# A segment softmax made tile by tile: sixteen edge tiles on the partitions, run sums by a matmul, and a stage that joins runs across tiles

**Profile.** One profiled execution on the slowest core, in us unless ns is written; L12 is line 12 of the kernel. 1 busy time (PEld: TensorE's weight loads), 2 busy tenths in 40 slices (PEclk: granted clock), 3 DMA queues, 4 the chain that ended last, 5 costly groups with the idle time before them and its releaser, 6 DMA issues. The chain is left out here.

```text
span 12411.2 us, 231519 instructions
## 1 busy us (share of the span) xinstructions
PE 8255.1 (67%) x43525; PEld 6069.9 (49%) x43525; DVE 7391.8 (60%) x19758; ACT 3809.7 (31%) x8650; POOL 8932.8 (72%) x7813
## 2 busy tenths in 40 slices
PE   0389999987655555555307999999999933333334
PEld 0256666655555555555305666666666622333333
DVE  3433333344555555555586999999999972222224
ACT  3122222221333333333203555555555501111111
POOL 2377777762688888888607888888888737777776
PEclk9999999995677777777658999999999955555555
DMA  5267777750577777777754666666666514555554
GB/s 226 63 178 207 212 209 208 209 139 19 123 142 140 140 143 142 140 141 143 138 144 137 167 167 167 167 166 167 167 168 167 149 47 125 130 129 129 129 129 124
DMA packets 2399712, 1842.19 MB, mean 148 GB/s; under 512 B 458290, under 2 KB 2102507, under 8 KB 2399068
## 3 DMA queue, kind: packets, MB, share of 16 engines
q1 hardware_dynamic: 1819878, 1246.40, 36.2%
q0 software_dynamic: 399616, 461.34, 20.6%
q10 hardware_dynamic: 180144, 133.66, 3.7%
HBM read 1314.36 MB, written 529.39 MB: 149 GB/s over the span
## 5 line engine op out<-in xcount | busy, mean ns | idle before, releaser
L1191 POOL DMA_INDIRECT added<-e_py,e_to x1568 | 2458.3, 1568 | 497.2 <-issue 381.3
L1501 POOL DMA_INDIRECT e_got<-by_node,e_idx x1568 | 1923.9, 1227 | 446.4 <-issue 374.4
L1812 POOL DMA_INDIRECT e_got<-by_node,e_idx x1568 | 1480.0, 944 | 633.7 <-issue 456.9
L709 POOL DMA_INDIRECT e_got<-by_node,e_idx x1568 | 1493.6, 953 | 489.1 <-issue 425.9
L1331 PE MATMUL e_pY<-e_mx,e_eq 128*128 128x130 f32 x3136 | 655.7, 373 | 1321.7 <-DVE e_mx L1268 1321.1
L1864 PE MATMUL e_pC<-ident,e_got 128*128 128x128 f32 x1568 | 435.6, 433 | 1337.9 <-DMA e_got<-by_node,e_idx 1336.3
L1331 PEld LDWEIGHTS e_pY<-e_mx,e_eq 128*128 128x128 f32 x3136 | 568.2, 271 | 1376.1 <-issue 723.0
L1864 PEld LDWEIGHTS e_pC<-ident,e_got 128*128 128x128 f32 x1568 | 280.5, 217 | 1492.8 <-issue 1294.2
L1832 DVE TENSOR_TENSOR_SCAN e_scan<-e_keep,e_scan,e_pC 128x512 f32<-128x512 bf16 x391 | 500.3, 1280 | 736.3 <-PE e_pT L1872 735.4
L1321 PE MATMUL e_pX<-e_win,e_oh 128*128 128x130 f32 x3136 | 819.9, 353 | 21.2 <-DVE e_low L1215 21.2
L1849 ACT COPY e_row<-e_pT 128x512 f32<-128x512 f32 x392 | 229.8, 586 | 1823.9 <-PE e_pT L1872 1822.5
(11 more groups left out here) (266 smaller groups left out, 23848.1 us busy)
## 6 DMA issues: line engine op xcount, KB each, us to landing
edge_rows<-e_row SPq DMA_DIRECT2D x784, 256.0 KB, 2.5
e_rel<-rank_in_window SPq DMA_DIRECT2D x588, 256.0 KB
e_win<-by_rank SPq DMA_DIRECT2D x2352, 64.0 KB
edge_rows<-e_row SPq DMA_DIRECT2D x392, 272.0 KB
e_new<-new_run SPq DMA_DIRECT2D x392, 256.0 KB
e_srow<-src_float SPq DMA_DIRECT2D x196, 512.0 KB
e_ea<-w_padded SPq DMA_DIRECT2D x196, 512.0 KB, 4.3
e_win<-by_rank SPq DMA_DIRECT2D x1176, 65.0 KB
```

What stands on the lines that cost most here:

```text
L709: pool.indirect_dma_start(out=got[b][:, j, :], out_offset=None, in_=plain, in_offset=bass.IndirectOffsetOnAxis(ap=idx[b][:, j:j + 1], axis ...
L1191: pool.indirect_dma_start(out=k.ADD[b % SETS * TPG + j], out_offset=bass.IndirectOffsetOnAxis(ap=to[b][:, j:j + 1], axis=0), in_=py[b][:, ...
L1501: pool.indirect_dma_start(out=got[b][:, j, :], out_offset=None, in_=plain, in_offset=bass.IndirectOffsetOnAxis(ap=idx[b][:, j:j + 1], axis ...
L1812: pool.indirect_dma_start(out=got[b][:, j, :], out_offset=None, in_=plain, in_offset=bass.IndirectOffsetOnAxis(ap=idx[b][:, j:j + 1], axis ...
```

**Timings so far.**

| | before |
|---|---|
| time, median of 3 runs | 12405.44 us (12399.88 to 12409.87) |
| profiled execution: time | 12413.34 us |
| profiled execution: span of the core | 12411.2 us |
| granted TensorE clock, mean of the span | 0.794 |
| busy share of the span: PE, DVE, ACT, POOL | 67%, 60%, 31%, 72% |

**Task.**

```python
msg_src = node_input @ w_src + b_src
msg_dst = node_input @ w_dst
message = msg_src[edge_src] + msg_dst[edge_dst]
rad_w = _radial_mlp(edge_scalars, fc_w1, fc_b1, fc_w2, fc_b2, fc_w3, fc_b3)   # 32 -> 64 -> 64 -> 128, silu
message = message * edge_attr * rad_w
message = message @ w_sep + b_sep
msg_h = message.reshape(n_edges, H, AH + VH)
alpha = _smooth_leaky_relu(msg_h[:, :, :AH])
value = msg_h[:, :, AH:]
score = jnp.einsum('ehk,ahk->eh', alpha, alpha_dot)
att = _segment_softmax(score, edge_dst, n_nodes)[..., None]
out = jax.ops.segment_sum(value * att, edge_dst, num_segments=n_nodes)
```

**Modification.** The pipeline of `layer2_edges` takes eight groups per turn of its loop instead of four. The scores of four groups, sixteen tiles x 8 heads, are packed on the 128 partitions of one 128x128 tile by matmuls into four blocks of 32 partitions. Two scans of 128 elements, one forwards and one backwards, give each edge its run's maximum within its tile; no scan goes across tiles. Weights `p` and maxima `high` are transposed back, so that an edge lies on a partition; the values are made in that layout too, are multiplied by the weights, and a matmul with a one-hot matrix of run ends (`ends`, from the new `end_col`) sums every run of a tile into its last row. The rows grow from 136 to 144 values (8 maxima more). GpSimd's two elementwise operations go, the gathered rows are added by a transpose instead of a matmul with the identity, and `setup_edges` and `setup_nodes` make `end_col`, the chain of tiles and the masks by head. A new stage, `join_runs`, then joins the runs that go on from one tile to the next: it loads the last row of every tile, scans over the 1,568 tiles, and gathers, mends and scatters one row per tile.

```diff
 def layer2_edges(k, a, plain, out_rows):
 # gpsimd
-            pipelined4(pool, n, ((steps_back, 9), (gather, 3)), DEEPEST)
+            pipelined4(pool, n, ((gather, 3),), DEEPEST, width=WIDE)
 # vector: maxima and sums (three scans of 512) are removed
+            def running(i, b):
+                if b % 4 != 3:
+                    return
+                q = b // 4
+                dve.wait_ge(s_S, quad(i, b))
+                dve.wait_ge(ldn[q], i * 16 + 16)
...
+                dve.tensor_tensor_scan(out=top[q][:], data0=new[q][:, 0:P], data1=pS, op0=ALU.add, op1=ALU.max,
+                                       initial=BIG).then_inc(s_top, 1)
+            def highest(i, b):
...
+                dve.tensor_tensor_scan(out=high[q][:, ::-1], data0=new[q][:, P:0:-1], data1=top[q][:, ::-1], op0=ALU.add, op1=ALU.max,
+                                       initial=BIG).then_inc(s_high, 1)
+            def shifted(i, b):
...
+                dve.tensor_tensor(d[:], pS, high[b // 4][:], ALU.subtract).then_inc(s_d, 1)
+            def run_ends(i, b):
...
+                dve.tensor_tensor(ends[b % 2][:], place[:].unsqueeze(1).to_broadcast([P, TPG, P]),
+                                  k.end_col[:, ds(i * (WIDE * TPG) + b * TPG, TPG)].unsqueeze(2).to_broadcast([P, TPG, P]),
+                                  ALU.is_equal).then_inc(s_ends, 1)
+            def weighted(i, b):
+                dve.wait_ge(s_w, nth8(i, b))
+                dve.wait_ge(s_V, nth8(i, b))
+                dve.tensor_tensor(pvx[b % 2][:, :, 0:P].rearrange("p j (h v) -> p j h v", h=H),
+                                  pV[:].rearrange("p (j h v) -> p j h v", j=TPG, h=H),
+                                  pvx[b % 2][:, :, P:].unsqueeze(3).to_broadcast([P, TPG, H, HV]), ALU.mult).then_inc(s_pv, 1)
-            pipelined4(dve, n, ((maxima, 9), (message, 6), (gated, 7), (onehot, 4), (sums, 9), (mlp_gated, 3, 1), (indices, 2)), DEEPEST)
+            pipelined4(dve, n, ((running, 9), (weighted, 14), (highest, 9), (message, 6), (shifted, 9), (gated, 7), (onehot, 4),
+                                (mlp_gated, 3, 1), (run_ends, 13), (indices, 2)), DEEPEST, width=WIDE)
 # scalar: attributes, alphas and mlp_activated do what they did
             def exponents(i, b):
+                if b % 4 != 3:
+                    return
...
+                act.activation(p[b // 4][:], d[:], ACT.Exp).then_inc(s_e, 1)
+            def narrow(i, b):
+                if b % 4 != 3:
+                    return
+                act.wait_ge(s_T, quad(i, b))
+                act.copy(pm[b // 4][:], pD[:, 0:2 * P]).then_inc(s_pm, 1)
+            def weights(i, b):
+                act.wait_ge(s_pm, quad(i, b))
...
+                act.copy(pvx[b % 2][:, :, P:], heads_of(b, 0)).then_inc(s_w, 1)
             def rows(i, b):
+                act.wait_ge(s_J, nth8(i, b))
...
+                for h in range(2):
+                    act.copy(row[b % 2][:, 2 * h:2 * h + 2, 0:P + H], joined[h])
+                act.copy(row[b % 2][:, :, P + H:], heads_of(b, 1)).then_inc(s_row, 1)
-            pipelined4(act, n, ((attributes, 3), (alphas, 7), (rows, 10), (exponents, 9), (mlp_activated, 3, 1)), DEEPEST)
+            pipelined4(act, n, ((attributes, 2), (alphas, 7), (weights, 14), (rows, 15), (exponents, 9), (narrow, 10), (mlp_activated, 3, 1)), DEEPEST,
+                       width=WIDE)
 # tensor
             def summed(i, b):
...
+                    pe.matmul(pM[:, at], win[b % 4][:, j, :], oh[b % 4][:, at], start=True, stop=False)
+                    pe.matmul(pM[:, at], got[b % 4][:, j, :], k.ident[:], start=False, stop=True, is_transpose=True)
+            def scores(i, b):
+                if b % 4 != 3:
+                    return
...
+                for j in range(TPG):
+                    for g in range(4):
+                        last = pe.matmul(pS[32 * g:32 * g + 32, :], head[:, j, :], z[b - 3 + g][:, j * P:(j + 1) * P],
+                                         start=(j == 0), stop=(j == TPG - 1), tile_position=(0, 32 * g))
+            def turned(i, b):
+                if b % 4 != 3:
+                    return
...
+                pe.transpose(pD[:, 0:P], p[q][:], k.ident[:])
+                pe.transpose(pD[:, P:2 * P], high[q][:], k.ident[:]).then_inc(s_T, 1)
             def value(i, b):
...
-                pe.matmul(pV[:], wv[:], mT[b][:], start=True, stop=True).then_inc(s_V, 1)
+                for j in range(TPG):
+                    at = slice(j * P, (j + 1) * P)
+                    last = pe.matmul(pV[:, at], mT[b][:, at], wv[:], start=True, stop=True)
+            def join(i, b):
+                pe.wait_ge(s_pv, nth8(i, b))
+                pe.wait_ge(s_ends, nth8(i, b))
...
+                for j in range(TPG):
+                    last = pe.matmul(joined[j // 2][:, j % 2, :], ends[b % 2][:, j, :], pvx[b % 2][:, j, :], start=True, stop=True)
+                last.then_inc(s_J, 1)
-            pipelined4(pe, n, ((alpha, 7), (to_rows, 10), (mlp_linear, 3, 1), (score, 8), (summed, 5), (value, 8), (attributes, 2)), DEEPEST)
+            pipelined4(pe, n, ((value, 14), (alpha, 7), (mlp_linear, 3, 1), (attributes, 2), (scores, 8), (summed, 5), (join, 15),
+                               (turned, 10)), DEEPEST, width=WIDE)
+def join_runs(k, rows):
...
+            sp.dma_start(last_rows[:, 0:full, :], ends[0:full * P].rearrange("(j p) d -> p j d", p=P)).then_inc(s_ld, 16)
...
+            for j in range(J):
+                pool.indirect_dma_start(out=head_rows[0:width(j), j, :], out_offset=None, in_=rows,
+                                        in_offset=bass.IndirectOffsetOnAxis(ap=idx[0:width(j), j:j + 1], axis=0)).then_inc(s_got, 16)
...
+            link(dve.tensor_tensor_scan(out=top[:, 1:], data0=chain_m[:], data1=mf[:], op0=ALU.add, op1=ALU.max, initial=BIG))
...
+            dve.tensor_tensor_scan(out=Ds[:, 1:], data0=r[:], data1=Df[:], op0=ALU.mult, op1=ALU.add, initial=0.0).then_inc(s_sum, 1)
+            dve.tensor_tensor_scan(out=Ns[:, 1:], data0=r[:], data1=Nf[:], op0=ALU.mult, op1=ALU.add, initial=0.0).then_inc(s_sum, 1)
...
         layer2_edges(k, a, plain2, rows2)
+        join_runs(k, rows2)
         update2(k, a, rows2)
```

More of the change, by code:

```diff
@@ L35 @@
 W1COLS = P + 2
-W2COLS = P + 8
+W2COLS = P + 16
+WIDE = 8
 BIG = -1.0e30
@@ L70, in uses, with nth8, after8, quad @@
     return (b - d) % SLOTS, i if steps == 0 else i + steps
-def stages(i, n, lags):
-    for b in range(SLOTS):
+def nth8(i, b, less=0):
+    return i * WIDE + (b + 1 - less)
+def after8(i, b, d):
+    return not isinstance(i, int) or i * WIDE + b >= d
+def quad(i, b, less=0):
+    return i * (WIDE // 4) + (b // 4 + 1 - less)
+def before8(i, b, d):
+    return (i, b - d) if b >= d else (i - 1, b - d + WIDE)
+def stages(i, n, lags, width=SLOTS):
+    for b in range(width):
         for stage, lag, *past in lags:
-            at, slot = i - (lag - b + SLOTS - 1) // SLOTS, (b - lag) % SLOTS
-            if not isinstance(at, int) or (at >= 0 and at * SLOTS + slot < n * SLOTS + sum(past)):
+            at, slot = i - (lag - b + width - 1) // width, (b - lag) % width
+            if not isinstance(at, int) or (at >= 0 and at * width + slot < n * width + sum(past)):
                 stage(at, slot)
-def pipelined4(eng, n, lags, deepest, peel_last=False):
-    extra = (deepest + SLOTS - 1) // SLOTS
+def pipelined4(eng, n, lags, deepest, peel_last=False, width=SLOTS):
+    extra = (deepest + width - 1) // width
     end = n - 1 if peel_last else n
     for i in range(min(end, extra + 1)):
-        stages(i, n, lags)
+        stages(i, n, lags, width)
     if end > extra + 1:
         with eng.Fori(extra + 1, end) as i:
-            stages(i, n, lags)
+            stages(i, n, lags, width)
     for i in range(end, n + extra):
-        stages(i, n, lags)
+        stages(i, n, lags, width)
 def pipelined(eng, n, body, deepest=2):
@@ L186, in setup_edges @@
     k.TB0, k.TB1, k.TB2 = (k.dram(f"by_rank_{n}", (k.NP + P, w)) for n, w in enumerate((P, W1COLS, P)))
[L187 to L188 removed]
+    s_fill, s_edge, s_in, s_f, s_dve, s_off, s_mask, s_out, s_tr, s_cp, s_head, s_ident, s_place, s_end = (
+        k.sem("se_" + x) for x in "fill edge in float dve off mask out tr cp head ident place ends".split())
     with ExitStack() as c, nc.Block() as block:
@@ L197, in setup_edges @@
         off = k.sb(c, "off", [Q, 1])
+        goes, pos, posend, end = (k.sb(c, f"q_e{n}", [Q, 2048]) for n in range(4))
+        chain_f, fresh_f, row_f, tile_row = (k.sb(c, f"q_t{n}", [Q, 16]) for n in range(4))
+        row_i = k.sb(c, "q_head_row", [Q, 16], I32)
         base_f, heads = k.sb(c, "base_f", [Q, 16]), k.sb(c, "heads_q", [Q, 16])
@@ L251, in _ @@
             sp.dma_start(q2(k.HEADS), heads[:]).then_inc(s_head, 16)
+            sp.wait_ge(s_end, 2)
+            for to, of in ((k.CHAIN, chain_f), (k.FRESH, fresh_f), (k.HEADROW, row_i)):
+                sp.dma_start(q2(to), of[:]).then_inc(s_out, 16)
```

(167 more changed lines are left out.)

368 lines of the change are left out of this document (255 added, 113 removed).

**Outcome.** Change in run time: +19.9%.

| | before | after |
|---|---|---|
| time, median of 4 runs | 12407.63 us | 14870.18 us (14863.37 to 14899.52) |
| ratio to before, 95% interval | | 1.199 (1.1972 to 1.2008) |
| span of the profiled execution | 12411.2 us | 14897.7 us |
| mean granted TensorE clock of the span | 0.794 | 0.741 |

A forecast was written before the change was run, and what follows sets the result against it. The prediction took a ring of waits through three engines, once per group of layer 2, as the bound: 12405 + 1530 (ring) + 300 (clock) + 130 (joining stage, setup) = about 14,350 us, range 13,500 to 15,300.

The forecast's parts named there:

- The step that found the ring: Layer 2: waits from the join through ScalarE, VectorE and TensorE back to it make 12.25 us a group, against 8.34.
- The step on the clock: TensorE, idle twice per group in layer 2, runs at layer 1's clock, 0.74: up to 650 us, 300 taken.
- The joining stage and the setup: The new joining stage and the setup together add about 130 us, an estimate.
- The ring at the full clock: Layer 2: 392 groups at 12.25 instead of 8.34 us add 1530 us.
- The way in which it would have ended faster: Layer 2: no ring, TensorE's 6.8 us a group limits, 600 us given back, kernel 11,930 us; chance of faster 0.09.

**Why the prediction was right, and where its sizes were off.**

**The main cause is the order in which each engine takes its stages.** ScalarE takes the row copies ahead of the MLP's activations. It did so before the change too, but then the copies waited for the second stage in TensorE's list (`to_rows`); now they wait for the join, the matmuls that sum each run into its last row, which stand second from the end. And VectorE now takes the weighted values, which wait for the alpha activations, ahead of the message, the product that the next matmuls need. That closes a ring through TensorE, ScalarE and VectorE which is passed once per group of 512 edges: 14.47 us per group, against 8.30 before, when VectorE was busy 98.7% of the time (TensorE was counted busy 99.0%; which of the two set that pace was not tried). With only these two orders on ScalarE and VectorE changed, and every instruction kept, a group took 7.02 us and the kernel 11,976.77 us. The order is worth 2893 us, more than the whole loss of 2463 us; what the clock lost is part of it, for the ring opens the idle time in which the clock falls. With both orders changed the kernel is faster than before, at 0.9654 of its time (0.9638 to 0.967). Moving the join forward in TensorE's list was not tried.

**The step that found the ring was right.** It was read from the four lists of stages and from who waits for whom: a step's waits were followed from the join through all engines back to the join, and durations read from the kernel before were added up along it. The sum was 12.25 us per group at 2.4 GHz. When twelve matmuls with unused results were added per group in TensorE's longest wait, the granted clock stayed at 1.00 and a group took 12.21 us. Luck has little part in this, for each leg fits: row copies and activations 2.15 us measured (2.1 forecast), gate 0.84 (0.7), MLP matmuls and attribute transpose 1.51 (1.3), attribute copy, alpha activations and weights 1.57 (1.7), weighted values and message 2.47 (2.1), window sums, pR (the MLP's last matmul) and join 3.81 (3.5), where the measured legs hold the handoffs that the forecast put at 0.5 us in all (its legs and handoffs add up to 11.9 us, where it says 12.0). The trace of the changed kernel shows directly that order held things up: the MLP's matmuls for an activation end by 9008.39 us, and the activation starts at 9020.42 us, behind row copies that waited 9.52 us for the join. The Trainium skill (page "TensorE: Matmul & The Clock Gate", section "Architectural detail: the array is 16× 32×32, not 1× 128×128") says that the queues of ScalarE and VectorE are strict first-in, first-out; the trace agrees, by these 12 us that a ready activation stood behind a copy.

**The step on the clock had the direction right and the size wrong.** The forecast took the mean granted clock of another stretch, 0.74, spread it over all of the ring's matmuls, which gave up to 650 us, and took 300 of them without a further reason. The clock cost 5657.6 - 4775.8 = 882 us over the layer, the changed kernel against the one with the added matmuls. The mean misled because the half clock did not fall evenly: TensorE waited up to 4.3 us for the message, and the work after this wait, window sums, pR and join, all of it on the ring, ran in part or wholly at 1.2 GHz. It took 6.25 us on average over 135 groups (5.1 to 7.1) against 3.81 at a clock of 1.00, and that is the whole difference between the two kernels there. The MLP's matmuls, later in the step, took 0.45 us a pass in either; the value matmuls between were slowed too (1.34 against 0.89 us to the alpha matmuls), but next to nothing waits for them: from the gate to the MLP's matmuls 0.85 us passed in one and 0.84 in the other. The Trainium skill (the same page, section "HAM oscillation — how this bites in real kernels") describes a loop in which each pass waits and so starts at half clock; this trace agrees in part, by pR's 2.07 us against 1.12 us in the slow groups, while in other groups the window sums started at the full clock and slowed on the way.

**The remaining terms were a little large.** The joining stage and the setup were put at 130 us; they took 70 + 7 us. The ring at the full clock was put at +1530 us and took 4775.8 - 3245.8 = 1530 us more than the kernel before. Together: 12,408 + 1530 + 882 + 77 = 14,897 us, near the measured 14,870 us and at the profiled span of 14,897.7 us; as all terms but the first are read from these traces, this shows only that none is missing. The forecast of 14,350 us, with its range of 13,500 to 15,300, was about 520 us short: 580 by the clock, less some 50 by the stage and the setup.

**The way in which it would have ended faster was priced nearly right.** It said that without the ring TensorE's work of about 6.8 us a group would be the limit, layer 2 give back 600 us and the kernel take 11,930 us. With both orders changed a group took 7.02 us, layer 2 gave back 500 us (3245.8 - 2745.3) and the kernel took 11,976.77 us, with TensorE busy 98% at a clock of 1.00 from 7500 to 9300 us. The total comes closer than the 600 did, because the stage and the setup cost less than forecast.

**The two links are not worth the same, and not additive.** With the activations alone put ahead of the row copies the kernel took 14,487.61 us (-383), with the message alone put ahead of the weighted values 12,802.48 us (-2068), with both 11,976.77 us (-2893). The first alone leaves TensorE waiting for the message (up to 4.4 us) and its clock at 0.75. A forecast of 13,950 us for it failed, mainly because it allowed 1.7 us a group for the clock, from a mean of 0.77 once more: from the window sums round to the alpha matmuls, all on the ring that is left, TensorE took 7.25 us on average, against 4.53 for the same work at a clock of 1.00, 2.7 us more. What each microsecond of that wait costs was not separated further.

**How the profile of the changed kernel says so.** After the change no engine was busy more than 70% in the stretch, the DMA engines 31%, and each of six waits came once per group. The Trainium skill (page "Perfetto Trace Analysis", section "Roofline") says that where the use of matmul and of memory are both low, stalls and dependencies set the time; the trace agrees for memory, with 31% of the DMA engines and 87 GB/s, and does not show the use of matmul, since TensorE's 70% is a busy share in which matmuls at half clock count in full.

**What to carry to other kernels.**

In a software pipeline, write down for each engine the order of its stages and follow the waits within one step: if a stage that waits for the step's last result stands ahead of one that the next step needs, the step costs the sum around the ring, and no saving of busy time shows. Put first on each engine what others wait for and what is already ready (here the message, then the activations), and last what only leaves the pipeline (the row copies). When a ring opens idle time on TensorE, ask which matmuls stand right behind the wait and whether they are on the ring: here 3.81 us of them took 6.25 us on average and 7.1 at most, and a mean clock spread over all matmuls hid that.

**What else the runs showed of the hardware.**

Adding useless work made the kernel faster: 2.94 us of matmuls per group in TensorE's idle time took the granted clock from 0.77 to 1.00 and 857 us off the time. The scores' matmuls are packed by fours into strips of 32 columns of the array: 32 passes of 128 columns (sixteen fp32 matmuls) took 1.08 us in all. With the added matmuls, at a clock of 1.00, they took the same 1.08 us, and there two passes of a window sum, 128 columns each, took 0.22 us (9005.94 to 9006.16), which makes an estimated 3.5 us for 32 in a row. That the four strips work side by side is read from these times; a kernel without the packing was not run. The timeline of the changed kernel has it in one line:

```profile
9008.58 1.08 PE L1804 MATMUL e_pD<-e_z,e_head 128*32 128x128 f32 x32
```

GpSimd's gathers took 959 ns each instead of 1232 ns before, in a stretch in which VectorE is busy 31% and GpSimd's own elementwise operations are gone. With both orders changed VectorE was busy 66% (7500 to 9300 us), and the gathers took 975 ns; so a busier VectorE alone adds little up to there. What a full VectorE and what GpSimd's own operations add was not tried apart.
